# Bias and gain rows widened on TensorE, a spreading matrix made on GpSimd, and three reordered steps in a two-layer transformer kernel

### Which function is being tuned?

```python
def _L0_attn_ref(hidden_states, ...):          # attention with a relative position term
    attn = einsum('bhld,bhrd->bhlr', q, k) * scale
    rel = einsum('bhld,lrd->bhlr', q, dist_emb[clip(r - l, -64, 8) + 64]) * scale
    attn = softmax(attn + rel); out = einsum('bhlr,bhrd->bhld', attn, v); return out @ Wo.T + bo
def _L0_ffn_ref(x, ...):
    n = layer_norm(x, g1, be1); x = x + n + (n @ mix_w + mix_b); res = x
    ...                                        # top 2 of 8 experts, silu
x = x + _L0_attn_ref(xn, ...) + _L0_ffn_ref(xn, ...)      # xn = layernorm(x)
x = x + _L1_attn_ref(xn, ...) + _L1_ffn_ref(xn, ...)      # L1_ffn: attention, then 8 experts with gelu
```

### What was edited?

The five rows are loaded once, into one partition, and TensorE widens them to 128 partitions (a matmul with one row of ones each, into free PSUM) behind the queries' projection `q.0`; ScalarE copies them to SBUF. The spreading matrix is no longer loaded, but copied by GpSimd from the identity. The values' projection `v.0` goes behind `spread.1`, and `take_v.0`, `bias0.0` and `var_x.1` of VectorE go behind `mask_spread.1`. `qk.4`, `high.4` and `low.4` go ahead in their lists, the `fill` of five before `most.16` goes, and two smaller fills at the start get shorter by one each.

```diff
 "tensor":
-        fill.10 turn_x.0 fill.2 q.0 v.0 k.0 turn_n1.0 k.1 q.1 spread.0 spread.1 fill.3 spread.2 fill.1 spread.3 fill.1
+        fill.9 turn_x.0 fill.1 q.0 widen_rows.0 k.0 turn_n1.0 k.1 q.1 spread.0 spread.1 v.0 spread.2 fill.1 spread.3 fill.1
...
-        turn_values.9 score.8 score.9 values.11 v.4 turn_values.10 fill.2 turn_values.11 values.12 turn_ao.2 score.10
-        score.11 turn_values.12 o.2 fill.1 score.12 qk.4 score.13 values.13 score.14 score.15 turn_hid.2 values.14
-        turn_values.13 logits.2 turn_values.14 up.32 v.5 values.15 fill.4 up.33 turn_values.15 qk.5 fill.5 most.16
+        turn_values.9 qk.4 score.8 score.9 values.11 v.4 turn_values.10 fill.2 turn_values.11 values.12 turn_ao.2 score.10
+        score.11 turn_values.12 o.2 fill.1 score.12 score.13 values.13 score.14 score.15 turn_hid.2 values.14
+        turn_values.13 logits.2 turn_values.14 up.32 v.5 values.15 fill.4 up.33 turn_values.15 qk.5 most.16
 "scalar":
-        copy_wq.0 take_x.0 high_q.0 high_k.0 take_n1.0 ...
+        copy_wq.0 take_x.0 high_q.0 take_rows.0 high_k.0 take_n1.0 ...
-        ... take_x.3 exp.24 take_values.11 exp.25 take_v.4 take_values.12 take_ao.2 exp.26 exp.27 exp.28 high.4 exp.29 ...
+        ... take_x.3 high.4 exp.24 take_values.11 exp.25 take_v.4 take_values.12 take_ao.2 exp.26 exp.27 exp.28 exp.29 ...
 "vector":
-        var_x.0 norm_x.0 var_n1.0 norm_n1.0 bias0.0 take_v.0 q_low.0 k_low.0 var_x.1 mask_spread.0 mask_spread.1
-        mask_spread.2 mask_spread.3 add_mix.0 ...
+        var_x.0 norm_x.0 var_n1.0 norm_n1.0 q_low.0 k_low.0 mask_spread.0 mask_spread.1 take_v.0 bias0.0 var_x.1 mask_spread.2 mask_spread.3 add_mix.0 ...
-        ... norm_x.3 bias1.3 divide.9 divide.10 divide.11 divide.12 add_o.2 var_x1.2 norm_x1.2 low.4 divide.13 ...
+        ... norm_x.3 low.4 bias1.3 divide.9 divide.10 divide.11 divide.12 add_o.2 var_x1.2 norm_x1.2 divide.13 ...
 "gpsimd":
-        root.0 copy_wk.0 root.1 far.0 spread_copy.0 mask.0 ...
+        root.0 copy_wk.0 root.1 spread_copy.0 far.0 mask.0 ...
...
+            load(sp, cols_loaded, cols[:, :], a["cols"])
+            load(sp, rows_loaded, rows_once[:, :], a["rows"][0:FIRST_ROWS].rearrange("(o r) d -> o (r d)", o=1))
             load(sp, mix_loaded, mixw[:, :], a["L0_ffn_mix_w"])
-            load(sp, rows_loaded, rows[:, 0:FIRST_ROWS, :], a["rows"][0:FIRST_ROWS].partition_broadcast(P))
...
-            load(act, cols_loaded, cols[:, :], a["cols"])
-            load(act, spread_loaded, spread_once[:, :], a["spread"])
...
+                elif what == "take_rows":
+                    act.wait_ge(rows_widened, 1)
+                    act.activation(rows[:, 0:4, :], score[0][:, 512:1024].rearrange("p (r d) -> p r d", r=4), ACT.Copy)
+                    act.activation(rows[:, 4, :], down_bank[:, 0:D], ACT.Copy).then_inc(rows_ready, 1)
...
-                    pool.wait_ge(spread_loaded, counts[spread_loaded])
-                    pool.tensor_copy(spread[0:2 * GD, :, :], spread_once[:, :].rearrange("p (h c) -> p h c", h=GH)
-                                     ).then_inc(spread_ready, 1)
+                    pool.wait_ge(eye_loaded, counts[eye_loaded])
+                    for half_ in range(2):
+                        own = slice(half_ * GD, (half_ + 1) * GD)
+                        pool.tensor_copy(spread[own, :, :].rearrange("p h (r d) -> p h r d", d=HD),
+                                         eye[own, own].rearrange("p (h d) -> p h d", d=HD).unsqueeze(2).broadcast_to(
+                                             (GD, GH, RHO, HD))).then_inc(spread_ready, 1)
...
                 elif what == "spread":
                     if i == 0:
-                        pe.wait_ge(spread_ready, 1)
+                        pe.wait_ge(spread_ready, 2)
+                        pe.wait_ge(rows_ready, 1)
...
+                elif what == "widen_rows":
+                    pe.wait_ge(rows_loaded, counts[rows_loaded])
+                    one = ones[0:1, :].bitcast(f32)
+                    pe.matmul(score[0][:, 512:1024], one, rows_once[:, 0:4 * D], start=True, stop=True)
+                    pe.matmul(down_bank[:, 0:D], one, rows_once[:, 4 * D:], start=True, stop=True).then_inc(rows_widened, 1)
```

More of the change, by code:

```diff
@@ L103 @@
         up.30 turn_values.7 down.27 score.1 up.31 most.14 most.15 values.8 turn_ao.1 down.28 down.29 o.1 score.2 score.3
-        down.30 turn_most.3 down.31 score.4 score.5 turn_values.8 values.9 score.6 score.7 values.10 turn_x.3
-        turn_values.9 score.8 score.9 values.11 v.4 turn_values.10 fill.2 turn_values.11 values.12 turn_ao.2 score.10
-        score.11 turn_values.12 o.2 fill.1 score.12 qk.4 score.13 values.13 score.14 score.15 turn_hid.2 values.14
-        turn_values.13 logits.2 turn_values.14 up.32 v.5 values.15 fill.4 up.33 turn_values.15 qk.5 fill.5 most.16
+        down.30 turn_most.3 down.31 score.4 score.5 turn_values.8 values.9 score.6 score.7 values.10 turn_x.3 turn_values.9 qk.4 score.8 score.9 values.11 v.4 turn_values.10 fill.2 turn_values.11 values.12 turn_ao.2 score.10
+        score.11 turn_values.12 o.2 fill.1 score.12 score.13 values.13 score.14 score.15 turn_hid.2 values.14
+        turn_values.13 logits.2 turn_values.14 up.32 v.5 values.15 fill.4 up.33 turn_values.15 qk.5 most.16
         most.17 up.34 down.32 most.18 turn_ao.3 up.35 o.3 most.19 down.33 most.20 most.21 up.36 down.34 most.22 down.35
@@ L119 @@
     "scalar": """
-        copy_wq.0 take_x.0 high_q.0 high_k.0 take_n1.0 high_k.1 high_q.1 exp.0 exp.1 take_x.1 take_hid.0 take_values.0
+        copy_wq.0 take_x.0 high_q.0 take_rows.0 high_k.0 take_n1.0 high_k.1 high_q.1 exp.0 exp.1 take_x.1 take_hid.0 take_values.0
         high_k.2 hidden.0 tanh.0 hidden.1 exp.2 tanh.1 router_exp.0 hidden.2 tanh.2 hidden.3 exp.3 tanh.3 hidden.4
@@ L129 @@
         hidden.29 tanh.29 hidden.30 tanh.30 exp.17 hidden.31 tanh.31 take_values.8 take_ao.1 exp.18 exp.19 take_most.3
-        exp.20 exp.21 take_values.9 exp.22 exp.23 take_values.10 take_x.3 exp.24 take_values.11 exp.25 take_v.4
-        take_values.12 take_ao.2 exp.26 exp.27 exp.28 high.4 exp.29 take_values.13 exp.30 take_hid.2 take_values.14
+        exp.20 exp.21 take_values.9 exp.22 exp.23 take_values.10 take_x.3 high.4 exp.24 take_values.11 exp.25 take_v.4
+        take_values.12 take_ao.2 exp.26 exp.27 exp.28 exp.29 take_values.13 exp.30 take_hid.2 take_values.14
         exp.31 router_exp.2 hidden.32 take_values.15 top_exp.2 hidden.33 high.5 hidden.34 take_ao.3 hidden.35 hidden.36
@@ L140 @@
     "vector": """
-        var_x.0 norm_x.0 var_n1.0 norm_n1.0 bias0.0 take_v.0 q_low.0 k_low.0 var_x.1 mask_spread.0 mask_spread.1
-        mask_spread.2 mask_spread.3 add_mix.0 q_low.1 partial_max.0 partial_max.1 mask_spread.4 partial_max.2
+        var_x.0 norm_x.0 var_n1.0 norm_n1.0 q_low.0 k_low.0 mask_spread.0 mask_spread.1 take_v.0 bias0.0 var_x.1 mask_spread.2 mask_spread.3 add_mix.0 q_low.1 partial_max.0 partial_max.1 mask_spread.4 partial_max.2
         minus_max.0 partial_max.3 mask_spread.5 minus_max.1 norm_x.1 mask_spread.6 var_x1.0 mask_spread.7 k_low.1
@@ L158 @@
         take_most.12 take_most.13 silu.29 add.13 divide.7 silu.30 take_most.14 silu.31 take_most.15 add_o.1 add.14
-        split_most.3 add.15 var_x.3 divide.8 norm_x.3 bias1.3 divide.9 divide.10 divide.11 divide.12 add_o.2 var_x1.2
-        norm_x1.2 low.4 divide.13 take_logits.2 divide.14 router.2 take_v.5 compare.2 divide.15 choose.2 take_most.16
+        split_most.3 add.15 var_x.3 divide.8 norm_x.3 low.4 bias1.3 divide.9 divide.10 divide.11 divide.12 add_o.2 var_x1.2
+        norm_x1.2 divide.13 take_logits.2 divide.14 router.2 take_v.5 compare.2 divide.15 choose.2 take_most.16
         low.5 take_most.17 take_most.18 take_most.19 add.16 take_most.20 add_o.3 take_most.21 add.17 take_most.22
@@ L168 @@
     "gpsimd": """
-        root.0 copy_wk.0 root.1 far.0 spread_copy.0 mask.0 gain_n1.0 mask.1 half_b1.0 root.2 mask.2 shift.0
+        root.0 copy_wk.0 root.1 spread_copy.0 far.0 mask.0 gain_n1.0 mask.1 half_b1.0 root.2 mask.2 shift.0
         shift.1 root.3 root.4 mask.3 shift.2 shift.3 gain_n1.1 shift.4 root.5 shift.5 mask.4 shift.6 clear.2 mask.5
@@ L235, in build @@
         wk_once = sb("wk_once", [P, G, GD])
-        spread_once = sb("spread_once", [2 * GD, GH * P])
+        rows_once = sb("rows_once", [1, FIRST_ROWS * D])
         wqk = sb("wqk", [P, 2, 2, P])
@@ L318, in build @@
         down_out = [down_bank[:, 0:T * D], value_bank[:, 2 * P:2 * P + T * D]]
-        x0_loaded, x1_loaded, eye_loaded, spread_loaded, const_loaded, cols_loaded, wq_loaded, wk_loaded, wv_loaded, wo_loaded = (
-            semaphore(n) for n in ("x0_loaded", "x1_loaded", "eye_loaded", "spread_loaded", "const_loaded", "cols_loaded", "wq_loaded", "wk_loaded",
+        x0_loaded, x1_loaded, eye_loaded, const_loaded, cols_loaded, wq_loaded, wk_loaded, wv_loaded, wo_loaded = (
```

(15 more changed lines are left out.)

### What does the profiler show before the change?

One profiled execution on the slowest core, in us unless ns is written; L12 is line 12 of the kernel. 1 busy time (PEld: TensorE's weight loads), 2 busy tenths in 40 slices (PEclk: granted clock), 3 DMA queues, 4 the chain that ended last, 5 costly groups with the idle time before them and its releaser, 6 DMA issues.

```text
span 277.7 us, 6304 instructions; the slowest of 8 cores (273.8 to 277.7 us)
## 1 busy us (share of the span) xinstructions
PE 258.2 (93%) x2387; PEld 217.2 (78%) x2387; DVE 188.6 (68%) x474; ACT 158.3 (57%) x309; POOL 62.2 (22%) x70
## 2 busy tenths in 40 slices
PE   5696989999999989899999999999999999999992
PEld 4475878988988889768887876778788777989992
DVE  2589988997877668698999954468887213164224
ACT  2230358463652664668337767994234999993440
POOL 6384153441543323341000001310000003001000
PEclk9889799999999999999999999999999999999997
DMA  4999797000000000056100000243300000000000
GB/s 98 226 274 269 177 292 235 1 4 1 0 2 2 0 2 0 2 167 175 40 2 19 2 19 2 78 117 99 90 4 20 21 2 2 2 0 20 2 0 19
DMA packets 15117, 17.28 MB, mean 62 GB/s; under 512 B 2080, under 2 KB 10672, under 8 KB 15088
## 3 DMA queue, kind: packets, MB, share of 16 engines
q1 hardware_dynamic: 14288, 16.50, 21.5%
q10 hardware_dynamic: 800, 0.39, 0.5%
HBM read 14.00 MB, written 2.36 MB: 59 GB/s over the span
## 4 chain that ended last, share of the span: by engine, by line
PE 76%; DVE 10%; ACT 4%; DMA 3%; issue 3%; POOL 2%; ACTq 1%; DVEq 0%; POOLq 0%
PE up_bank L1074 13%; PE down_bank L1093 10%; PE value_bank L1093 9%; PE score L1074 6%; PE value_bank L992 5%; PE score L925 5%; PE small L857 3%; PE score L1026 3%; DMA wv<-in_L_attn_Wv 3%; PE score L1040 3%; PE value_bank L985 2%; PE score L912 2%; DVE pm L1285 2%; PE small L849 2%; PE score L966 2%
## 5 line engine op out<-in xcount | busy, mean ns | idle before, releaser
L602 ACT ACTIVATE probs<-score 128x1024 f32<-128x1024 f32 x48 | 47.8, 1025 | 15.8 <-PE score L966 11.6
L1074 PE MATMUL up_bank<-hidT,w 128*128 128x256 f32 x176 | 46.9, 389 | 1.2 <-ACT half_up L577 0.8
L724 POOL TENSOR_TENSOR rstd<-ve,half 128x2 f32<-128x2 f32 x12 | 8.6, 720 | 147.5 <-DVE ve L1225 147.4
L577 ACT ACTIVATE half_up<-up_bank,half_b 128x256 f32<-128x256 f32 x64 | 27.0, 476 | 24.2 <-PE up_bank L1074 21.9
L1325 DVE TENSOR_REDUCE most<-score 128x4 f32<-128x1024 f32 x32 | 38.1, 1222 | 3.7 <-PE score L1026 2.3
L1074 PEld LDWEIGHTS up_bank<-hidT,w 128*128 128x128 f32 x176 | 30.2, 190 | 6.8 <-ACT half_up L577 2.2
L1093 PE MATMUL down_bank<-w,hT 128*128 128x128 f32 x256 | 32.9, 277 | 0.0
L1093 PE MATMUL value_bank<-w,hT 128*128 128x128 f32 x256 | 32.8, 277 | 0.0
L1093 PEld LDWEIGHTS down_bank<-w,hT 128*128 128x128 f32 x256 | 31.1, 192 | 1.5 <-issue 0.2
L1093 PEld LDWEIGHTS value_bank<-w,hT 128*128 128x128 f32 x256 | 30.9, 192 | 1.1
L1406 DVE SCALAR_TENSOR_TENSOR hT<-tanh_up,half_up 128x512 f32<-128x512 f32 x32 | 22.7, 715 | 3.8 <-ACT tanh_up L585 2.9
(11 more groups left out here) (173 smaller groups left out, 412.1 us busy)
## 6 DMA issues: line engine op xcount, KB each, us to landing
w<-in_L_ffn_w SPq DMA_DIRECT2D x2, 1024.0 KB, 11.1
w<-in_L_ffn_We SPq DMA_DIRECT2D x2, 1024.0 KB, 11.2
by_head<-halves SPq DMA_DIRECT2D x8, 256.0 KB, 2.6
ks<-by_head SPq DMA_DIRECT2D x12, 128.0 KB, 2.8
qs<-by_head SPq DMA_DIRECT2D x12, 128.0 KB, 2.9
qs<-mostT SPq DMA_DIRECT2D x4, 128.0 KB, 2.7
rows<-in_rows SPq DMA_DIRECT2D x1, 448.0 KB, 5.2
rows<-in_rows SPq DMA_DIRECT2D x1, 320.0 KB, 8.1
```

The costliest lines, as they stand in the source:

```text
L577: last = act.activation(half_up[:, i % 2, ft % 2, :], src, ACT.Identity, scale=0.5, bias=half_b1[:, at])
L602: act.activation(probs[:, x % KEPT, :], src[:, :], ACT.Exp, scale=SCALE).then_inc(probs_ready.sem, 1)
L1074: last = pe.matmul(hidden_bank(i)[:, (ft % 2) * L:(ft % 2 + 1) * L], w1[:, layer_of(f), e, ft * P:(ft + 1) * P], hidT[:, f % B, :], start= ...
```

### How long did it take before?

| what | value |
|---|---|
| time, median of 3 | 280.25 us (280.02 to 281.51) |
| profiled execution | 279.48 us, span of its slowest core 277.7 us |
| spans of cores 0 to 7, us | 275.8, 273.8, 275.0, 277.7, 275.2, 274.0, 275.5, 275.3 |
| mean granted clock of cores 0 to 7 | 0.983, 0.993, 0.989, 0.982, 0.983, 0.993, 0.983, 0.989 |
| busy on core 3 | TensorE 93%, VectorE 68%, ScalarE 57%, GpSimd 22% |
| granted clock, 12 to 16 us | core 3: 0.58; the seven others: 1.00 |
| granted clock, 24 to 31 us | 0.52 to 0.86 |
| VectorE, start | masking of one spread step 0.69 us; take_v.0 0.49 us; bias0.0 0.42 + 0.42 us |
| VectorE, near 167 us | bias1.3 from 166.94 to 168.28 us |
| attention 4 | high.4 0.62 us (ScalarE), low.4 0.69 us (VectorE) |

### What did the forecast say?

The prediction took the slowest core, and chains of short steps on TensorE, VectorE and ScalarE, to bound the kernel. Start -1.4 us plus middle +1.7 us made +0.3 us: 280.6 us, range 278.0 to 282.8.

### What happened to the run time?

The changed kernel took 288.96 us (median of seven executions, 284.32 to 289.23) against 280.02 us for the kernel before in the same comparison (277.74 to 282.73): slower by 8.9 us.

A forecast was written before the change was run, and what follows sets the result against it.

The forecast's parts named there:

- The step waits on VectorE, and values.12 slips by about 2.9 us: Middle: low.4 waits for the high half to about 170.3 us; divide.9 begins near 172.4 us, values.12 slips about 2.9 us.
- The missing projection and fills give back 1.2 us, so the middle costs 1.7 us net: Before most.16: the missing projection and 1.35 us of fills give back some 1.2 us, leaving the middle +1.7 us net.
- strongest way to the slower side: Before turn_values.10: TensorE's new idle lowers its clock, costing another 1.4 us or more, 282.3 us; chance of slower 0.35.
- The first scores of every core come near 18.3 us, and the slowest core gains 1.4 us: Start: first scores 1.7 us earlier on core 3, 1.1 us later on core 4; slowest core gains 2.5, pays 1.1 us.
- three VectorE steps between two masks: Start: take_v, bias0 and var_x.1 (0.49, 0.84, about 1.0 us) fall between second and third mask, where TensorE waits.

### Why was the prediction wrong?

The prediction was 280.6 us, no change; the kernel took 288.96 us. The main cause of the slowdown that every execution has is one VectorE step placed too early in the middle: the low half of attention 4's queries and keys, put ahead of the biases and the first division, waits there for a projection that has not run, and all behind it waits too. From xT of layer 1 to the first score of the last attention it takes up to 49.64 us in place of 46.07 us, some 3.6 us more; with that one step moved behind the division, and all else as changed, 46.7 us. In four of the seven executions, and so in the median, a late core adds +4.8 us, the largest single part: one core whose TensorE runs at half speed until some 18 us; with one more fill in each of the two trimmed places none of four had it, and the kernel took 284.23 us.

- *The step waits on VectorE, and values.12 slips by about 2.9 us.* Right in mechanism: this step, the matmuls of the values behind the division, slipped by 3.3 us.
- *The missing projection and fills give back 1.2 us, so the middle costs 1.7 us net.* This step failed, and the term at fault is the lowered clock, which the sum put at nothing. The middle cost 3.2 to 3.6 us on the eight cores. TensorE, idle for 1.36 and 0.61 us, dropped to a granted clock of 0.57 just as 32 matmuls of the values came up (1.93 us in place of 1.08), and the delay grew to 4.4 us. Where the clock held, on five cores of the kernel before with the middle's reorder alone, the delay stayed at 3.3 us and the cost was 2.25 us, so the lowered clock makes up to 1.3 us. The give-back was near the forecast: 1.1 us there, 0.86 us here, where without the fills TensorE's chain of waits runs through two table loads of ScalarE of 1.28 us each. The Trainium skill, page "ScalarE: Activation LUTs", section "What ACT_TABLE_LOAD costs", gives about 1283 ns for one; the trace agrees. The prediction named the lowered clock as its strongest way to the slower side, with another 1.4 us or more, and that happened.
- *The first scores of every core come near 18.3 us, and the slowest core gains 1.4 us.* This step failed. The wait for the values weights did go, as predicted, but the first scores came at 20.0 to 20.95 us on seven cores, as late as on the worst core before (20.03 us), and by the changed kernel with only the middle undone the slowest core lost 1.4 us. The prediction set three VectorE steps between two masks, by its own figures some 2.3 us, and let them delay the first scores of a good core by 1.1 us, with no reason given for the difference. The block took 3.1 us: the values' matmuls waited for the first mask, and one of bias0's additions took 0.78 in place of 0.42 us beside GpSimd. All but 0.2 us of it told: the first scores came 2.8 us later than on such a core before. TensorE stood idle for some 2 us, and on six of eight cores its clock fell behind it. The widening is not what delays: the mask ahead of the block ended at 15.05 us, where it ended at 15.26 us before, and the kernel before with the new order alone has its first scores at 20.6 to 22.5 us without any widening, though its block is longer, with an addition of 2.00 us beside GpSimd. How the loss divides between the place of the values' matmuls and VectorE's order stays open.
- *Not seen at all:* that a fill fewer ahead of the first transposition and of the queries' projection lets a core start at half speed. It adds 4.8 us in four of seven executions and so sets the median. That the fills are the cause rests on counts: in the profiled executions the queries' projection took 2.05 us on 5 of 32 cores with the short fills and on none of 32 with the long ones, and no execution of the changed kernel with the long fills had a late core, in four. A chance of 2 to 3% is left, and why it takes one core and not another stays open.

On the slowest core +1.6 us at the start, +4.8 us of the late core and +3.2 us in the middle make 277.7 us into 287.2 us.

### What carries over to other kernels?

When a step moves forward in an engine's list, compare the time at which its input is ready with the time at which the next step could have run: here VectorE waited 3.55 us at a step while a ready one stood behind it. The idle time that this makes on TensorE can cost twice, once as a wait and once as matmuls at the lower clock behind it (2.25 us where the clock held here, up to 3.6 us where it fell). Fills that look spare can matter to the clock, so judge a trimmed one by the slowest core of several executions, and not by one core's trace.

### What did the runs show of the hardware?

- VectorE next to GpSimd, with the biases of layer 0 put back ahead of the masks: an addition of 128x256 took 2.00 us in place of 0.42 us, and a tensor_scalar of 128x2 1.58 us in place of 0.17 us; each ended within 0.3 us of GpSimd's mask beside it.
- The profile's clock column did not show the late start: on core 6 of the changed kernel, with the queries' projection at 2.05 us in place of 1.10 us, this window (stretch, length, busy time of PE, PEld, DVE, ACT and POOL, granted clock, DMA share, GB/s) reads 1.00:

```profile
9.00:12.00 3.00, 3.00 (x7) 1.31 (x5) 1.73 (x4) 0.84 (x2) 1.72 (x4) 1.00 0.86 184
```

  The durations tell it: nearly twice as long is the lower of the two levels, 1.2 in place of 2.4 GHz. The Trainium skill, page "TensorE: Matmul & The Clock Gate", Part 1, "What's actually happening", says that "the default state is throttled, and activity releases the throttle"; a core that starts slow and rises at some 18 us agrees with that, and why it rises so late, with TensorE busy throughout 9 to 16 us, stays open.
- The same idle time does not lower the clock everywhere: in the middle's reorder alone three of eight cores ran the same 32 matmuls of the values in 1.67 to 1.93 us and five in 1.08 us. In the whole change all eight cores paid, with 1.43 to 1.93 us.
